# Attention on one core: the sums of the softmax inverted in place by VectorE, and a new order of GpSimd's work in the projection

**Trace summary.** How to read it: one execution, slowest core, us unless ns; L and a number is a source line. 1 busy time by engine, 2 the same in 40 slices (tenths; PEclk the granted TensorE clock), 3 DMA queues, 4 the chain that set the end, 5 groups by cost and what they waited for, 6 DMA issues and landing times. The chain is left out here.

```text
span 1993.7 us, 27937 instructions
## 1 busy us (share of the span) xinstructions
PE 1816.4 (91%) x10057; PEld 1378.5 (69%) x10085; DVE 1365.3 (68%) x2455; ACT 944.6 (47%) x1783; POOL 788.9 (40%) x669
## 2 busy tenths in 40 slices
PE   6688887799999999997999499999999999999997
PEld 3466665455555555552666399999899999989996
DVE  7488874565656566561699697677777777776774
ACT  4222221355555555554344422565566556655663
POOL 0344455666566666632000022333343334333332
PEclk9898998699999999998999699999999999999999
DMA  9354554633434333321787732788888888878884
GB/s 326 127 176 141 173 164 158 146 80 80 92 88 98 89 91 82 84 60 57 263 286 246 242 90 50 206 264 256 240 260 264 268 271 247 278 228 249 272 255 91
DMA packets 172113, 355.87 MB, mean 178 GB/s; under 512 B 22756, under 2 KB 75878, under 8 KB 160296
## 3 DMA queue, kind: packets, MB, share of 16 engines
q1 hardware_dynamic: 144840, 287.73, 45.2%
q0 software_dynamic: 25600, 57.70, 13.9%
q10 hardware_dynamic: 1536, 8.66, 1.1%
HBM read 248.13 MB, written 103.58 MB: 176 GB/s over the span
## 5 line engine op out<-in xcount | busy, mean ns | idle before, releaser
L780 DVE TENSOR_REDUCE c_mx<-c_unit 128x2 f32<-128x832 f32 x256 | 252.9, 1020 | 211.8 <-PE c_unit L943 211.4
L864 ACT ACTIVATE c_e<-c_ps 128x512 f32<-128x512 f32 x416 | 244.6, 602 | 239.5 <-PE c_ps L957 212.1
L1550 DVE TENSOR_TENSOR f_w_low<-f_raw,f_w_high 128x704 fp32r<-128x704 f32 x256 | 221.3, 911 | 58.1 <-ACT f_w_high L1679 58.1
L752 POOL TENSOR_TENSOR c_es<-c_e 128x512 f32<-128x512 f32 x128 | 164.0, 1302 | 168.4 <-ACT c_e L864 168.4
L1517 POOL DMA_INDIRECT out<-f_y,f_row_at x64 | 116.7, 1824 | 264.6 <-DMA out<-f_z,f_token_at 114.4
L113 POOL DMA_INDIRECT ahead_rows<-kv_scratch,ahead_rowidx x208 | 197.5, 950 | 58.3 <-issue 55.3
L1679 ACT CAST f_w_high<-f_raw 128x704 fp32r<-128x704 f32 x256 | 185.3, 782 | 55.6 <-PE f_up L1755 55.6
L957 PE MATMUL c_ps<-c_q,ahead_kt 104*128 104x512 f32 x384 | 171.2, 459 | 5.5 <-ACT c_e L864 3.2
L943 PE MATMUL c_unit<-ahead_kt,c_q 96*128 96x416 f32 x512 | 150.5, 379 | 11.1 <-DVE c_mx L780 9.0
L1502 POOL TENSOR_TENSOR f_xs_low<-f_xraw,f_xs_high 128x512 fp32r<-128x512 f32 x32 | 44.8, 1401 | 291.1 <-ACT f_xs_high L1671 291.1
L1699 ACT ACTIVATE f_silu<-f_up 128x352 f32<-128x352 f32 x128 | 59.4, 464 | 203.8 <-PE f_up L1755 203.8
(11 more groups left out here) (223 smaller groups left out, 4327.5 us busy)
## 6 DMA issues: line engine op xcount, KB each, us to landing
f_raw<-w SPq DMA_DIRECT2D x64, 1408.0 KB, 6.7
f_raw<-w SPq DMA_DIRECT2D x64, 512.0 KB, 7.7
kv_scratch<-b_kvrow SPq DMA_DIRECT2D x32, 512.0 KB, 3.4
c_q<-qh_scratch SPq DMA_DIRECT2D x64, 256.0 KB, 5.2
f_raw<-w SPq DMA_DIRECT2D x64, 192.0 KB, 9.1
a_x<-x SPq DMA_DIRECT2D x8, 1024.0 KB, 10.3
xnt_scratch<-a_xt ACTq DMA_DIRECT2D x8, 1024.0 KB, 6.5
b_x<-xnt_scratch SPq DMA_DIRECT2D x8, 1024.0 KB, 6.2
```

What stands on the lines that cost most here:

```text
L752: nc.gpsimd.tensor_tensor(es[:, u, j], e[:, u, j], e[:, u, 4 + j], ALU.add).then_inc(added, 1)
L780: nc.vector.tensor_reduce(mx[:, h, 2 * m:2 * m + 2, j], unit_of("scores", g, h, p)[:, :, 0:SLOTS], AX_X, ALU.max).then_inc(s1_read, 1)
L864: nc.scalar.activation(e[:, tt % 2, n], ps[at % 2][:], ACT.Exp, scale=SCALE).then_inc(exp_done, 1)
L1550: nc.vector.tensor_tensor(w13[1][:, at], raw13[:, r % 2, k], w13[0][:, at].bitcast(F32), ALU.subtract).then_inc(w13_low, 1)
```

**Old kernel.**

- time, median of three: 2000.07 us (1997.97 to 2001.64)
- the profiled execution's own time: 1995.52 us
- its span: 1993.7 us
- busy over the span: PE, DVE, ACT, POOL: 1816.4, 1365.3, 944.6, 788.9 us
- mean granted clock of TensorE: 0.961
- DVE maxima of attention (L780): 256 x, 1020 ns each
- DVE busy in 188 to 238 us (projection): 42.55 of 50 us
- first and last column sums in attention: 398.6 and 933.0 us

**Computes.**

```python
q, k, v = heads(h @ Wq + bq), heads(h @ Wk + bk), heads(h @ Wv + bv)   # 16, 8, 8 heads of 32
q, k = rotary(q), rotary(k)
routing = sigmoid(h @ Wr + br)                     # one value per token and head
_, idx = top_k(routing, int(1024 * 0.4))           # 409 keys for each head
scores = einsum("bhqd,bhkd->bhqk", q, k) / sqrt(32)
probs = softmax(where(mask(idx), scores, -inf))
out = einsum("bhqk,bhkd->bhqd", probs, v) @ Wo + bo
x = x + out
x = x + moe(layernorm(x))                          # 64 experts, 6 per token, plus a shared one
```

**Patch.** VectorE inverts all 512 columns of `c_psm` in four pieces of 128 straight into `c_wide`, one after each of the maxima 1 to 4 of the next step, and after maximum 5 multiplies `c_pout` with it into `c_att`. The two copies by ScalarE, the two sets of turns by TensorE and the widening are gone. The first two thirds of the weighing move from piece 10 to piece 11 and wait for the scaling of the step before; the sums wait for the four inversions of the step before. The identity stays loaded from the projection, and the engines wait for fewer of the constants at the start of attention. In the projection GpSimd subtracts the low part of k and rotates ahead of the low parts of x, ScalarE splits x ahead of the copy of v, and the merge of the ranking is one tile earlier. The feed-forward loads and splits its first tile of x ahead of the shared weights.

```diff
-    MERGE = TILES - 6
+    MERGE = TILES - 7
+    GATHER = TILES - 4
@@ projection, ScalarE
-                copy_v(n)
                 if a + 1 < HALVES:
                     for k in SPLIT_AT[jj]:
                         split(a + 1, k)
+                copy_v(n)
@@ projection, GpSimd
+                if n:
+                    low_k(n - 1)
+                rotate(n)
                 if a + 1 < HALVES:
                     if jj == 0 and a >= 1:
                         pool.wait_ge(kv_projected, PER * a)
                     for k in SPLIT_AT[jj]:
                         low_x(a + 1, k)
-                if n:
-                    low_k(n - 1)
-                rotate(n)
@@ attention, SyncE and GpSimd
-            sp.dma_start(ident[:], t["ident"]).then_inc(consts, 16)
+            nc.gpsimd.memset(v_last[:], 0.0).then_inc(set_up, 1)
             nc.gpsimd.memset(ma[:], 0.0).then_inc(set_up, 1)
...
-            nc.gpsimd.memset(v_last[:], 0.0).then_inc(set_up, 1)
@@ attention, VectorE
-            def invert(tt):
-                dve.wait_ge(sums_turned, tt + 1)
-                nc.vector.reciprocal(inv[:], psm[:, 0:HALF:DH]).then_inc(inverted, 1)
-                dve.wait_ge(inverted, tt + 1)
-                if tt:
-                    dve.wait_ge(spread, tt)
-                nc.vector.tensor_copy(wide[:].rearrange("p (c o) -> p c o", o=DH),
-                                      inv[:].rearrange("p (c o) -> p c o", o=1).broadcast_to([P, 4 * MQ, DH])).then_inc(widened, 1)
+            def invert(tt, piece):
+                if piece == 0:
+                    dve.wait_ge(sums_done, tt + 1)
+                    if tt:
+                        dve.wait_ge(att_done, tt)
+                cols = slice(piece * P, (piece + 1) * P)
+                nc.vector.reciprocal(wide[:, cols], psm[:, cols]).then_inc(inverted, 1)
 
             def normalise(tt):
                 g, h = divmod(tt, 2)
-                dve.wait_ge(out_copied, tt + 1)
-                dve.wait_ge(spread, tt + 1)
-                rows = att[:, g % 2, h * HALF:(h + 1) * HALF]
-                nc.vector.tensor_tensor(rows, rows, psm[:], ALU.mult).then_inc(att_done, 1)
-
-            dve.wait_ge(set_up, MEMSETS)
+                dve.wait_ge(pv_done, tt + 1)
+                dve.wait_ge(inverted, 4 * tt + 4)
+                if h == 0 and g >= 2:
+                    dve.wait_ge(att_stored[g % 2], 16 * (g // 2))
+                nc.vector.tensor_tensor(att[:, g % 2, h * HALF:(h + 1) * HALF], pout[:], wide[:], ALU.mult).then_inc(att_done, 1)
+
+            dve.wait_ge(set_up, 2)
...
-                    if p == (2 if h == 0 else 3) and tt >= 1:
-                        invert(tt - 1)
+                    if 1 <= p < 5 and tt >= 1:
+                        invert(tt - 1, p - 1)
                     if p == 5 and tt >= 1:
                         normalise(tt - 1)
@@ attention, ScalarE
-                    if n == (4 if h == 0 else 3) and tt >= 1:
-                        copy_out(tt - 1)
...
-                    if n == 5 and tt >= 1:
-                        copy_sums(tt - 1)
@@ attention, TensorE
                 if c == 0:
                     pe.wait_ge(v_moved, 5 * (g + 1))
                     if tt:
-                        pe.wait_ge(out_copied, tt)
+                        pe.wait_ge(att_done, tt)
...
             def sum_third(tt):
                 if tt:
-                    pe.wait_ge(att_done, tt)
+                    pe.wait_ge(inverted, 4 * tt)
+                else:
+                    pe.wait_ge(set_up, MEMSETS)
...
-                    if n == 7 and tt >= 1:
-                        turn_sums(tt - 1)
-                    if n == 10 and tt >= 1:
-                        spread_inverses(tt - 1)
-                    if live and n == 10:
+                    if live and n == 11:
                         weigh(tt, 0)
                         weigh(tt, 1)
@@ feed-forward, SyncE and ScalarE
+            load_x(0)
             load13(0, t["sw13"][0])
-            load_x(0)
+            load_x(1)
             load13(1, t["sw13"][1])
...
-            load_x(1)
...
+            high_xs(0)
             for k in range(KD):
                 high_sup(0, k)
-            high_xs(0)
```

More of the change, by code:

```diff
@@ L107, in __init__ @@
         self.kt = ctx.enter_context(nc.sbuf_tensor("ahead_kt", [P, 2, 4, self.KTW], F32R))
+        self.ident = ctx.enter_context(nc.sbuf_tensor("ahead_ident", [P, P], F32))
         self.indexed = ctx.enter_context(nc.semaphore("ahead_indexed"))
@@ L304, in project_and_rank @@
         wh, wl, bias3, ones = qkv.high, qkv.low, qkv.bias, qkv.ones
-        ident = sb("b_ident", [P, P])
+        ident = ahead.ident
         x = sb("b_x", [P, 2, KD, HALF])
@@ L459, in _ @@
                     nc.vector.tensor_copy(keyf[:, TOPK:], keyf[:, TOPK - 1:TOPK].broadcast_to([ROWS, LISTED - TOPK])).then_inc(kept, 1)
-                if n == MERGE + 1:
+                if n == MERGE + 2:
                     dve.wait_ge(key_turned, 1)
@@ L542, in _ @@
                         low_x(a + 1, k)
-                if n:
-                    low_k(n - 1)
-                rotate(n)
-                if n == MERGE + 2:
+                if n == GATHER:
                     pool.wait_ge(ahead.indexed, ahead.FULL + 4)
@@ L550, in _ @@
                         pool.wait_ge(kv_stored[u], 16 * (S // P // 2))
-                if n >= MERGE + 2:
-                    for piece in range(3 * (n - MERGE - 2), 3 * (n - MERGE - 1)):
+                if n >= GATHER:
+                    for piece in range(4 * (n - GATHER), min(4 * (n - GATHER + 1), ahead.PIECES)):
                         ahead.gather(nc, t, 0, piece)
             low_k(TILES - 1)
-            for piece in range(3 * (TILES - MERGE - 2), ahead.PIECES):
-                ahead.gather(nc, t, 0, piece)
         @block.tensor
@@ L593, in _ @@
                     turn(n - 1)
-                if n == MERGE:
+                if n == MERGE + 1:
                     pe.wait_ge(kept, 2)
@@ L628, in attend @@
         psum = lambda name: ctx.enter_context(nc.psum_tensor(name, [P, 512], F32))
-        ident = sb("c_ident", [P, P])
+        ident = ahead.ident
         rows, kt, gathered = ahead.rows, ahead.kt, ahead.gathered
@@ L641, in attend @@
         v_last = sb("c_v_last", [P, 2, 4, DH])
-        sums = sb("c_sums", [P, HALF])
-        inv = sb("c_inv", [P, 4 * MQ])
         wide = sb("c_wide", [P, HALF])
@@ L649, in attend @@
         pout, psm = psum("c_pout"), psum("c_psm")
-        consts, set_up = sem("c_consts"), sem("c_set_up")
+        set_up = sem("c_set_up")
         q_in = [[sem(f"c_q_in{s}{h}") for h in range(2)] for s in range(2)]
@@ L655, in attend @@
         s2_done, exp_done, pv_done, added, att_done = (sem(f"c_{n}") for n in ("s2_done", "exp_done", "pv_done", "added", "att_done"))
-        sums_done, sums_out, out_copied, sums_turned, inverted, widened, spread = (
-            sem(f"c_{n}") for n in ("sums_done", "sums_out", "out_copied", "sums_turned", "inverted", "widened", "spread"))
+        sums_done, inverted = sem("c_sums_done"), sem("c_inverted")
         att_stored = [sem(f"c_att_stored{s}") for s in range(2)]
@@ L737, in _ @@
                 nc.gpsimd.memset(ones_last[j * DH:j * DH + LAST, j], 1.0).then_inc(set_up, 1)
+            pool.wait_ge(set_up, MEMSETS)
             def gather(g, n0, n1):
@@ L864, in exp @@
                 nc.scalar.activation(e[:, tt % 2, n], ps[at % 2][:], ACT.Exp, scale=SCALE).then_inc(exp_done, 1)
[L866 to L879, removed]
             for tt in range(-2, STEPS + 1):
@@ L997, in sum_rest @@
                 last.then_inc(sums_done, 1)
[L999 to L1012, removed]
             for tt in range(-2, STEPS + 1):
```

**After the run.** Change in run time: +6.8%.

The changed kernel took 2135.12 us (2133.6 to 2135.67) against 1999.02 us: ratio 1.068, 95% interval 1.0667 to 1.0694, so 136 us slower. Its profiled span is 2133.9 us, its mean granted clock 0.925.

A forecast was written before the change was run, and what follows sets the result against it. TensorE looked like the limit in attention, with the new order putting VectorE on the path. About 3.4 us in each of 29 steps gave +100 us; less gains at the starts, +90 us: 2090 us, range 2040 to 2130.

The forecast's parts named there:

- The weighing must now wait for VectorE's scaling: Attention: weighing waits for scaling, not ScalarE's copy; the order, free before, would now cost 1.4 us.
- An inversion of 128 columns takes 0.95 us: VectorE in attention: 0.95 us (0.7 to 1.2) per inversion at 4 to 8 ns a column; four make 3.8 us.
- About 3.4 us a step, +100 us: Attention: weighing starts 3.9 us later, 0.5 us returned; about 3.4 us in each of 29 steps, +100 us.
- The two copies by ScalarE are ones that nothing waits for: Attention: the change removes two ScalarE copies, claimed to be awaited by nothing; no size given.
- A score piece and a pair that now run ahead of the weighing return 0.5 us: TensorE in attention: a score and a pair now ahead of the weighing give back 0.5 us of its later start.
- TensorE's saved turns vanish in the wait: Attention: two sets of four turns removed per step, some 1.2 us of TensorE over 32 steps, bring no gain.
- Some 10 us come back from the start of attention, the projection's order and the feed-forward's start: Gains outside attention's steps: start of attention without a 9.9 us wait, loads leaving perhaps 4; projection perhaps 5; feed-forward 1 or 2.
- The strongest other way: Attention: one column per cycle, maxima under other waits, 1.2 us a step and starts kept: 1955 us; faster given 0.08.

**Why the prediction was right in its direction and too small in its size.**

The main cause: TensorE weighs V in program order, and the change put the weighing behind VectorE. It waits for the scaling that ends VectorE's chain of maxima and inversions, and it moved behind one more score pair that waits for VectorE too. A step of attention went from 17.18 to 21.60 us. With ScalarE's copy put back, so that the weighing no longer waits for the scaling, the kernel took 2053 us in place of 2135; with the weighing also moved back ahead of that score pair it took 2001 us, level with the 1999 of before, although VectorE still did four inversions of 0.94 us in each step. The length of the inversions is the other half of it: with plain copies in their place and the new wait kept, the kernel took 2029 us. At least a third of the loss is TensorE's clock, which fell to its lower level for most weighings: with the wait filled by matmuls of no use the kernel took 2085 us.

Point by point:

- *The weighing must now wait for VectorE's scaling; that order was free before and is not any more.* Right. TensorE stands 1.5 us directly ahead of the weighing, released by the scaling. With the inversions replaced by copies of 281 ns, the kernel was still 30 us slower than before (2028.6 us), and 46 us slower than with the wait taken out too (1982.9 us).
- *An inversion of 128 columns takes 0.95 us, estimated from 16 columns at 248 ns and 4 columns at 146 ns.* Right, with some luck: 943 ns. The two rows alone give (248 - 146) / 12 = 8.5 ns a column, which is 1.2 us for 128, the upper end of the range that was named. From 16 to 128 columns that is (943 - 248) / 112 = 6.2 ns a column; a copy of the same 128 columns takes 281 ns in all. The Trainium skill's page "VectorE: DVE Perf Modes", section "First, the fixed hardware budget", says that VectorE's reciprocal goes through divide operations that repeat, eight times by its count, and is not one simple step. The 943 against 281 ns agree in kind; what each repeat costs no run here shows.
- *About 3.4 us a step, +100 us.* This is the step that failed: it was 4.42 us, 137 us over the stage. The term left out is TensorE's clock. Ahead of a weighing TensorE was now busy for 5.33 of 8.00 us, and the weighing then got a granted 0.50, 1.2 GHz, and took 3.64 us for what had taken 1.92 at a granted 1.00. The run that filled the wait with matmuls of no use kept the clock at 1.00 and took 2084.7 us, 50 us less, with a step of 20.15 us; the 2.97 us that it still had above the step before, 92 us over the stage, are what is left for the wait, a little less than the 3.4 us and 100 us forecast for it. The timeline agrees: the weighing started 3.3 to 3.4 us later behind the last sums than before, where 3.9 was forecast.
- *The two copies by ScalarE are ones that nothing waits for.* Wrong for one of them in what it was worth. The next weighing was released by the copy of the weighed V; that wait shows in no row because the copy was always done in time. With this copy alone put back, the kernel took 2053.1 us, 82 us less.
- *A score piece and a pair that now run ahead of the weighing return 0.5 us.* Not tested as it was meant, since no run moves the weighing alone while it waits for the scaling. Where it does not wait for the scaling, the move costs: with the copy put back, the kernel took 2053.1 us with the pair ahead of the weighing and 2001.2 with it behind.
- *TensorE's saved turns vanish in the wait.* It fits. With the wait and the inversions both out the kernel took 1982.9 us, 0.9% under the kernel before; in the changed kernel nothing of that is seen. No run puts the turns back alone.
- *Some 10 us come back from the start of attention, the projection's order and the feed-forward's start.* Wrong in size. With attention as before and these other parts changed the kernel took 1999.8 us, no difference. The first sums of attention did start 2.7 us earlier in the changed kernel's trace, of which some 2 us are the shorter wait for constants, where 4 were forecast; the projection gave nothing that can be seen.
- *The strongest other way, an inversion of one column per cycle hidden under other waits, 1955 us.* It was out on both counts: 6.2 ns a column, and even a plain copy in its place left the kernel at 2028.6 us.

So the mechanism and the price of the inversion held, and the two sizes that missed, the clock (some 45 to 50 us, left at nothing) and the gifts at the starts (about 10 us less), both pushed the time up, out of the range at 2135 us.

Open: the stretch behind attention is 5 us longer in the changed kernel's trace, while it is 1 us longer with only the other parts changed.

**What to carry to other kernels.**

When a releaser moves from a nearly idle engine to one with a long chain of work, price the wait by the end of that chain, in the order in which both engines run, and not by the busy sums: VectorE had room for all four inversions (2001 us, level with the kernel before, with the copy and the weighing's old place), and behind the new wait the same inversions cost 107 us (2135 against 2029 with plain copies). Then look at what TensorE does right after the new wait: if its rows show a lower granted clock after gaps, the work behind the gap takes longer too (3.64 us here for 1.92). An early copy that frees an accumulator, even on another engine, can be worth far more than its own time (0.58 us of ScalarE in each of 32 steps here, 82 us of the kernel).

**What the runs showed of the hardware that was not expected.**

- The clock fell without a long standstill: no wait of TensorE in the changed kernel's attention was over 1.9 us, but it was busy for only 5.33 of 8.00 us, with several short waits, and the weighing that followed was granted 0.50. In the run with copies for inversions, a weighing behind a wait of 1.29 us still took 1.93 us, the time of the full level.
- Matmuls of no use made the kernel faster: 493 of them, into a bank about to be overwritten, took the granted clock of attention from 0.84 to 1.00 (560 to 720 us) and the time from 2135 to 2085 us.
- The reciprocal costs 6.2 ns a column beyond the first 16, so 128 columns (943 ns) cost about as much as reducing 832 columns to their maximum (0.96 to 1.03 us).
